# Two searches for a quantile: counting on a second level of kept maxima, and three trials a round in the second search

## The chip, the cores and the metric

One NeuronCore of a Trainium2 chip runs the whole program; the other seven do nothing. The metric is the device time of one execution in microseconds (us). Matrix products run on TensorE (PE in the profile, its weight loads PEld), the rest on VectorE (DVE), ScalarE (ACT) and GpSimd (POOL); SyncE (SP) issues most transfers.

## The reference, cut to what matters

The reference has two blocks, each an attention and a feed-forward part, over 16 sequences of 256 tokens of width 512 (4,096 tokens). The change touches the last part alone, a feed-forward of 2,048 hidden neurons whose two inputs are rounded to 8-bit integers and whose two weight matrices are rounded to -1, 0 or 1:

```
def _quant_act_int8(x):
    amax = jnp.maximum(jnp.quantile(jnp.abs(x), 1.0 - 0.005), EPS)
    s = QMAX / amax
    q = jnp.clip(jnp.round(x * s), QMIN, QMAX) / s

h = _layernorm(x, ln_g, ln_b)          # 4096 x 512
h = _qlinear(h, w1)                    # quantises h and w1, then the product: 4096 x 2048
h = jax.nn.gelu(h, approximate=False)
out = _qlinear(h, w2)                  # quantises h and w2
```

So two exact quantiles are needed: one over 2,097,152 magnitudes (the normalised input), and one over 8,388,608 (what GELU returns). Each is an order statistic: the value of rank 10,487 from the top (joined with its neighbour above), and the value of rank 41,944 from the top. The gain and the bias of the layer norm are drawn per channel (`ln_b` has a spread of 0.414), so that single neurons answer much more often than others.

## The kernel before, in words

Up to `phase2b3` (line 1085) the kernel computes everything ahead of the last feed-forward; its normalised input stays in on-chip memory as `hid`, 128 partitions (token within a tile) by 32 tiles by 512. While it is made, L1478 keeps in `cand` the eight greatest magnitudes of each segment of 128 (128 segments a partition, 1,024 columns). Then come, one behind the other, with a barrier of all engines between them:

1. `quantile1` (line 1656) finds the first quantile. A sixteen-round search fixes two bits of the answer a round. In a round DVE makes three trial values (L1775), counts two of them over the 1,024 columns of `cand` (L1778), ACT counts the third with a Relu (L1710) and a Sign that sums (L1712), PE adds the counts of all partitions (L1728), and DVE picks the greatest trial that still has the rank (L1787, L1789). Beside it ACT turns the first weight matrix into signs (L1705, two thresholds, 2,048 columns at a time, in rounds 1 to 8), PE transposes them (L1554), and DVE writes the integers to `w1T` (L1785). After the rounds `next_above` finds the neighbour above (L1762 to L1769, L1636 to L1640). Then a test: if the eighth, least kept maximum of a segment reached the answer (L1793 to L1797), more might have been left out, and a flag sends DVE and PE through a slow search over all values.
2. `quantise_hidden` rounds `hid` and transposes it to `qT`.
3. `product_tops` (line 1912): in eight steps of 512 tokens PE forms the first product (L1904, 32 groups of sixteen matmuls), ACT applies GELU (L1951) into one of three buffers, SP spills them to memory, and DVE keeps the eight greatest of every segment of 8 tokens by 16 neurons (L1963, 64 a step) in `cand2`, 4,096 columns.
4. `quantile2` (line 1967) finds the second quantile. What enters GELU is an integer times one scale, so the search is over a 17-bit integer, one bit a round: DVE makes the trial (L1601, L2058), ACT takes its GELU (L2035), ACT and DVE count 2,304 and 1,792 columns (L2037, L2061), PE adds (L2013, L2015), DVE decides (L1605, L1608). The second weight matrix is turned into signs, transposed and written to `w2T` beside it (L2031, L1554, L2065).
5. `ffn` (first call) rounds the activations, multiplies them by `w2T` (L2260) and adds the residual (L2335). On the way ACT counts with a Sign (L2279) how many of **all** 8,388,608 activations exceed GELU of the found integer plus a half, and at the end L2349 compares the count with the rank; L2351 writes `flag`.
6. `quantile2_of_all` (line 2074) and a second `ffn` stand behind `when(...)`: each engine loads `flag` and jumps over them if it is 0.

The slow search of step 6 and the test that leads to it, which the change does not touch:

```
dve.tensor_scalar(worse[:, :], bo[0][0][:, 0:1], float(2 * rank - N2), None, ALU.is_ge)   # L2349
...
with eng.Fori(0, NB) as j:                       # L2092: 8 steps
    with eng.Fori(0, FC) as fc:                  # L2093: 16 groups of neurons
        body(j, fc, i * PER + j * FC + fc)
...
pe.wait_ge(counted, before + 1)                  # PE waits for DVE's last instruction of the chunk before
z_product(pe, bz[:, :], Sliced(w1T, fc), qT, 0, j * TB).then_inc(z_full, 1)
...
with act.Fori(0, BITS) as i:                     # 31 bits
```

A chunk there is four matmuls of 512 columns on PE, one GELU of 512 columns on ACT, and on DVE a magnitude, a count that sums and an addition of one column, each waiting for the one before.

Of the kernel before, what the change touches and what calls it, by code (L numbers as in the profile page):

```python
# [114 lines left out]

BITS = 31
# [4 lines left out]
def radix_four():  # L121

    top, sign = 0x7F7FFFFF, 1 << 31
    rows = [[1 << 30, top, top, 0, sign | (top - 1)]]
    for r in range(1, ROUNDS):
        low = BITS - 1 - 2 * r
        rows.append([1 << low, 2 << low, 3 << low, 0, sign | ((2 << low) - 1)])
    return rows


def shape_constants():
# [20 lines left out]
        "c_ibits": np.tile((1 << np.arange(16, -1, -1)).astype(f), (P, 1)),  # L152
# [1372 lines left out]
IBITS = 17  # L1525
# [4 lines left out]
NC2 = NB * (TB // OCT) * 8  # L1530
# [11 lines left out]


WQ = 4
WC = FC * D // WQ
GQ = WC // D

# [10 lines left out]
class Search:  # L1558
# [5 lines left out]
    def __init__(self, nc, es, name, K, integers=False, sems=None):  # L1564
        sbt = lambda n, s, d=F32: es.enter_context(nc.sbuf_tensor(f"{name}_{n}", s, d))

        kind, self.nbits, self.join = (F32, IBITS, ALU.add) if integers else (I32, BITS, ALU.bitwise_or)
        self.cur, self.trial, self.keep = sbt("cur", [P, 1], kind), sbt("trial", [P, 1], kind), sbt("keep", [P, 1], I32)
        self.bits, self.K, self.table = sbt("bits", [P, self.nbits], kind), K, "c_ibits" if integers else "c_bits"
        self.cnt, self.least, self.least1 = sbt("cnt", [P, 1]), sbt("least", [P, 1]), sbt("least1", [1, 1])  # L1570
        self.above, self.ones, self.ident = sbt("above", [P, 1]), sbt("ones", [P, P]), sbt("ident", [P, P])
        self.flag = sbt("flag", [P, 1], I32)
        self.tot = es.enter_context(nc.psum_tensor(f"{name}_tot", [P, 512], F32))
        self.s = {n: sems[f"{name}_{n}"] for n in self.NAMES}

    def as_float(self, a):
        return a[:, :] if self.join == ALU.add else a[:, :].bitcast(F32)
# [16 lines left out]
    def find(self, dve, n, count, rank, unrolled=False):  # L1594
# [60 lines left out]

def quantile1(nc, cand, hid, K, amax, w1, asum, w1T, gam, th, nth):
# [3 lines left out]
    SIGN = {1 + i: i for i in range(2 * WQ)}  # L1660
    TURN = {3 + 2 * k + i: (GQ * k + 2 * i, GQ * k + 2 * i + 1) for k in range(WQ) for i in range(2)}
    with ExitStack() as es:
        sw = es.enter_context(semaphores(nc, "qa_", [f"{q}_{n}" for q in ("q1", "q1s") for n in Search.NAMES] + """w_in quads_in trial_ready
            above_done act_counted counted4 told4 step4 consts halfid_done sums_full tsum_done gamma_done th_done signs_done turn_full turn_taken""".split()))
        fast, slow = Search(nc, es, "q1", K, sems=sw), Search(nc, es, "q1s", K, sems=sw)
        sbt = lambda n, s, d=F32: es.enter_context(nc.sbuf_tensor("q1_" + n, s, d))
        junk, junk2, junk_a, above = sbt("junk", [P, NC1]), sbt("junk2", [P, NC1]), sbt("junk_a", [P, NC1], BF16), sbt("over", [P, NC1])
        eighth, parts = sbt("eighth", [P, 1]), sbt("parts", [P, TILES // 2])
        quads, trial = sbt("quads", [P, ROUNDS * WAYS], I32), sbt("trial4", [P, WAYS], I32)
        cnt4, sel4 = sbt("cnt4", [P, WAYS - 1]), sbt("sel4", [P, WAYS - 1])  # L1670
        W = sbt("w", [P, FC * D])
        sink, tsum, eps = sbt("sink", [P, B], BF16), sbt("tsum", [P, 2]), sbt("eps", [P, 1])
        signs = [[sbt(f"signs{i}{k}", [P, WC], BF16) for k in range(2)] for i in range(2)]
# [4 lines left out]
        as_float = lambda a: a.bitcast(F32)  # L1678

        @block.sync  # L1680
        def _(sp):
            sp.dma_start(quads[:, :], K["c_quads"]).then_inc(sw["quads_in"], 16)
            fast.load(sp)
            sp.dma_start(W[:, :].rearrange("p (c k) -> p c k", c=FC), w1.rearrange("(c p) k -> p c k", p=P)).then_inc(sw["w_in"], 16)
# [3 lines left out]
        def _(act):  # L1688
# [9 lines left out]
            def sign(i):  # L1698
                c, k = divmod(i, 2)
                if i == 0:  # L1700
                    act.wait_ge(sw["w_in"], 16)
                    act.wait_ge(sw["th_done"], 2)
                if c >= 2 and k == 0:
                    act.wait_ge(sw["turn_full"], GQ * (c - 1))
                act.activation(signs[c % 2][k][:, :], W[:, c * WC:(c + 1) * WC], ACT.Sign, bias=(nth, th)[k][:, 0:1]).then_inc(sw["signs_done"], 1)  # L1705

            act.wait_ge(sw["consts"], 1)
            for r in range(ROUNDS):
                act.wait_ge(sw["trial_ready"], r + 1)
                act.activation(above[:, :], cand[:, :], ACT.Relu, bias=as_float(trial[:, WAYS - 1:WAYS])).then_inc(sw["above_done"], 1)  # L1710
# [7 lines left out]
                if r in SIGN:  # L1718
                    sign(SIGN[r])

        @block.tensor
        def _(pe):
            n = Count(pe)
            pe.wait_ge(sw["consts"], 1)
            for r in range(ROUNDS):
# [7 lines left out]
                for g in TURN.get(r, ()):  # L1733
                    k = g // GQ
                    if g == 0:
                        pe.wait_ge(sw["halfid_done"], 1)
                    pe.wait_ge(sw["signs_done"], 2 * (k + 1))
                    if g >= 2:
                        pe.wait_ge(sw["turn_taken"], g - 1)
                    ternary_turn(pe, bturn[g % 2], signs[k % 2], halfid, g % GQ).then_inc(sw["turn_full"], 1)  # L1740
            pe.wait_ge(fast.s["const_in"], n.next(fast.s["const_in"], 32))
            fast.answer_next(pe, n)
            fast.total(n, pe)
# [9 lines left out]
        def _(dve):  # L1753
            n = Count(dve, fast.s["aside"])
            dve.memset(fast.ones[:, :], 1.0)
# [3 lines left out]
            dve.wait_ge(sw["consts"], 1)  # L1759

            def count(i, trial, op):
                dve.tensor_scalar(junk[:, :], cand[:, :], trial, 0.0, op, ALU.add, accum_out=fast.cnt[:, :]).then_inc(fast.s["asked"], 1)  # L1762

            def least_above(found):
                dve.tensor_scalar(junk[:, :], cand[:, :], found, 3e38, ALU.is_le, ALU.mult).then_inc(fast.s["own"], 1)
                dve.wait_ge(fast.s["own"], n.next(fast.s["own"]))
                dve.tensor_tensor(junk[:, :], junk[:, :], cand[:, :], ALU.max).then_inc(fast.s["own"], 1)
                dve.wait_ge(fast.s["own"], n.next(fast.s["own"]))
                dve.tensor_reduce(fast.least[:, :], junk[:, :], AX.X, ALU.min).then_inc(fast.s["asked"], 1)  # L1769
# [21 lines left out]
            fast.next_above(dve, n, count, least_above, rank_above)  # L1791

            dve.tensor_reduce(eighth[:, :], cand[:, :].rearrange("p (k e) -> p k e", e=8)[:, :, 7], AX.X, ALU.max).then_inc(fast.s["own"], 1)  # L1793
            dve.wait_ge(fast.s["own"], n.next(fast.s["own"]))
            dve.tensor_tensor(fast.cnt[:, :], eighth[:, :], fast.cur[:, :].bitcast(F32), ALU.is_ge).then_inc(fast.s["asked"], 1)
            dve.wait_ge(fast.s["told"], n.next(fast.s["told"]))
            dve.tensor_scalar(fast.flag[:, :], fast.tot[:, 0:1], 0.5, None, ALU.is_ge).then_inc(fast.s["flag_done"], 1)  # L1797
            fast.finish(dve, n, amax, (low, high))
            dve.wait_ge(fast.s["flag_done"], 1)
# [112 lines left out]
def product_tops(nc, qT, w1T, gam, amax, zs, Gs, g_d, cand):  # L1912

    with ExitStack() as es:
        bz = [es.enter_context(nc.psum_tensor(f"p7_z{i}", [P, QUAD, TB], F32)) for i in range(2)]
        s = es.enter_context(semaphores(nc, "p7_", ["scale_own", "scale_done", "z_full", "gelu_done", "max_done"] + [f"spilled{i}" for i in range(len(Gs))]))
# [35 lines left out]

        @block.vector
        def _(dve):
# [4 lines left out]
            for j in range(NB):  # L1959
                dve.wait_ge(s["gelu_done"], (j + 1) * NQ4)  # L1960
                for k in range(TB // OCT):
                    c = (j * (TB // OCT) + k) * 8
# [4 lines left out]
def quantile2(nc, cand, K, zs, cut, small, amax, w2, w2T, th, nth, perm):  # L1967

# [3 lines left out]
    assert high == 0  # L1972


    NA = 9 * NC2 // 16
    SIGN = {1 + 3 * c + k: (c, k) for c in range(WQ) for k in range(2)}
    TURN = {2 + 3 * k + i: (GQ * k + 2 * i, GQ * k + 2 * i + 1) for k in range(WQ) for i in range(2)}
    with ExitStack() as es:
        s = es.enter_context(semaphores(nc, "qb_", [f"q2_{n}" for n in Search.NAMES] + ["found", "gelu_done", "trial_ready", "at_done", "signed", "halfid_done", "w_in", "signs_done", "turn_full", "turn_taken"]))
        fast = Search(nc, es, "q2", K, integers=True, sems=s)  # L1980
        junk = es.enter_context(nc.sbuf_tensor("q2_junk", [P, NC2 - NA], BF16))
# [445 lines left out]
```

## Time and profile before

| | us |
|---|---|
| median of three runs | 1516.33 (1514.25 to 1517.3) |
| the profiled execution, its own time | 1514.46 |
| its span in the profile | 1512.7 |
| busy: PE / DVE / ACT / POOL | 1229.6 / 988.5 / 733.8 / 352.1 |
| mean granted TensorE clock (1 is full speed) | 0.89 |

A row of a timeline gives the start, the duration, the engine, the line and operation, what is written from what, and how often; in brackets stands the idle time ahead of it and who ended it. A row of the windows gives a stretch from and to, its length, the busy time of each engine with its number of instructions, the granted clock of TensorE, the busy share of the transfer engines and GB/s.

### The profile page before, as it was taken

How to read it: one execution, taken by the hardware profiler on the slowest of the kernel's cores; microseconds unless marked ns; L12 is line 12 of the kernel's file. 1: busy time of each engine (PE TensorE's matmuls, PEld its weight loads, DVE VectorE, ACT ScalarE, POOL GpSimd, SP SyncE). 2: the span in 40 equal slices, each digit the busy share in tenths (PEclk: the TensorE clock that was granted, in tenths of full speed). 3: DMA queues.
4: the chain of work that ended last, by engine and by line, in shares of the span. 5: the costliest groups of instructions: out<-in, count | busy, mean ns of one | idle time of the engine just before them, and what ended most of it. 6: DMA issues, size and time to landing. Idle time of an engine off the chain costs nothing. (4 is left out here: it accounts for less than half of the span.)

```text
span 1512.7 us, 24622 instructions
## 1 busy us (share of the span) xinstructions
PE 1229.6 (81%) x8796; PEld 868.7 (57%) x8818; DVE 988.5 (65%) x2309; ACT 733.8 (49%) x1129; POOL 352.1 (23%) x339
## 2 busy tenths in 40 slices
PE   6899999999999845999993999992414998254996
PEld 5788888888888735766651556651313443242442
DVE  5567766667766633444433599994766588776873
ACT  3233333333343321456432466663936555587990
POOL 1233333333343230111000276663000000000010
PEclk9999999999999967999997999995555999556998
DMA  6132222221222119688668999933000677114973
GB/s 207 36 111 73 71 78 85 92 95 70 71 76 91 57 56 363 214 292 309 245 235 325 383 335 332 328 140 138 3 1 2 276 303 305 63 56 159 417 286 141
DMA packets 89717, 261.77 MB, mean 173 GB/s; under 512 B 9584, under 2 KB 21008, under 8 KB 81424
## 3 DMA queue, kind: packets, MB, share of 16 engines
q1 hardware_dynamic: 78976, 226.81, 40.0%
q0 software_dynamic: 7664, 32.51, 6.3%
q10 hardware_dynamic: 2976, 1.14, 0.3%
q8 instruction: 58, 0.95, 0.3%
q14 instruction: 43, 0.35, 0.1%
HBM read 155.32 MB, written 105.12 MB: 172 GB/s over the span
## 5 line engine op out<-in xcount | busy, mean ns | idle before, releaser
L921 PEld LDWEIGHTS p_sel<-p_pick,p_xp 128*128 128x128 bf16 x1536 | 89.2, 100 | 59.2 <-issue 34.1
L921 PE MATMUL p_sel<-p_pick,p_xp 128*128 128x128 bf16 x1536 | 100.5, 223 | 25.5 <-DMA p_xp<-xparts 22.5
L1904 PE MATMUL p_z<-qT,w1T 128*128 128x512 bf16 x501 | 111.2, 382 | 3.0 <-PEq L113 2.5
L1059 DVE COPY p_selT<-p_sel 128x512 f32<-128x512 f32 x64 | 44.3, 692 | 104.3 <-PE p_sel L921 104.3
L2236 POOL DMA_DIRECT2D p_y<-residual x8 | 8.4, 1053 | 401.5 <-POOLq L113 341.6
L2260 PE MATMUL p_o<-w2T,p_Gq 128*128 128x512 bf16 x376 | 86.2, 387 | 6.8 <-DVE p_Gq L2317 6.4
L1963 DVE MAX8 cand<-hid 128x8 f32<-128x128 f32 x384 | 74.7, 276 | 23.9 <-ACT hid L1951 23.9
L1904 PEld LDWEIGHTS p_z<-qT,w1T 128*128 128x128 bf16 x512 | 50.3, 98 | 63.8 <-issue 4.2
L1004 ACT ACTIVATE p_selT<-p_sel 128x512 f32<-128x512 f32 x64 | 38.2, 597 | 91.2 <-PE p_sel L921 91.2
L341 PE MATMUL p_M<-p_ctxTh,p_Wkh 128*128 128x256 f32 x256 | 75.8, 296 | 1.9 <-DVE p_Wkl L667 1.9
L341 PE MATMUL p_M<-p_xnTh,p_Wqh 128*128 128x256 f32 x256 | 75.0, 293 | 1.1 <-DVE p_V L740 1.1
L341 PE MATMUL p_M<-p_ctxTl,p_Wkh 128*128 128x256 f32 x256 | 72.9, 285 | 0.0
L341 PE MATMUL p_M<-p_ctxTh,p_Wkl 128*128 128x256 f32 x256 | 72.9, 285 | 0.0
L341 PE MATMUL p_M<-p_xnTh,p_Wql 128*128 128x256 f32 x256 | 72.0, 281 | 0.0
L341 PE MATMUL p_M<-p_xnTl,p_Wqh 128*128 128x256 f32 x256 | 71.9, 281 | 0.0
L2260 PEld LDWEIGHTS p_o<-w2T,p_Gq 128*128 128x128 bf16 x384 | 38.2, 100 | 53.3 <-DVE p_Gq L2317 6.1
L511 ACT ACTIVATE p_qT<-p_M,p_bqT 128x256 f32<-128x256 f32 x64 | 26.9, 471 | 84.0 <-PE p_M L341 84.0
L1253 PE MATMUL p_O<-p_cin,p_eT 128*128 128x512 f32 x128 | 62.4, 614 | 2.2 <-ACT p_eT L1321 2.2
L1951 ACT ACTIVATE hid<-p_z,zs 128x2048 f32<-128x2048 f32 x24 | 47.2, 1967 | 33.0 <-PE p_z L1904 32.8
L1728 PE MATMUL q_tot<-q_cnt,q_ones 128*128 128x4 f32 x32 | 9.2, 359 | 65.1 <-DVE q_junk L1778 33.1
L1235 PE MATMUL p_S<-p_ctxT,p_xnT 128*128 128x256 f32 x256 | 60.8, 380 | 0.2 <-ACT p_xnT L1307 0.2
L962 PE MATMUL p_lay<-p_f,p_inner 64*128 64x512 f32 x208 | 58.5, 638 | 2.8 <-DVE p_stage L1051 2.8
(319 smaller groups left out, 3499.7 us busy)
## 6 DMA issues: line engine op xcount, KB each, us to landing
inter_d<-p_stage SPq DMA_DIRECT2D x64, 512.0 KB, 4.2
p_rows<-inter_d SPq DMA_DIRECT2D x32, 1024.0 KB, 10.0
activations<-hid SPq DMA_DIRECT2D x24, 1024.0 KB, 3.9
p_cin<-in_ctx_dram SPq DMA_DIRECT2D x32, 512.0 KB, 5.3
xparts<-p_parts SPq DMA_DIRECT2D x16, 768.0 KB, 3.2
hid<-activations SPq DMA_DIRECT2D x10, 1024.0 KB, 9.1
p_xp<-xparts SPq DMA_DIRECT2D x3, 3072.0 KB, 25.2
p_xin<-in_x_dram SPq DMA_DIRECT2D x16, 512.0 KB, 4.2
```

Source lines behind the costliest of these rows:

```text
L341: mm = pe.matmul(out, left[a][:, c, lcols], right[e][:, c, rcols], start=(k == 0), stop=(k == len(terms) - 1))
L511: a = act.activation(dst[:, c, :], bM[k][:, (c % 2) * S:(c % 2 + 1) * S], ACT.Identity, bias=bias[:, c:c + 1])
L921: mm = pe.matmul(bsel[u % 2][:, k * P:(k + 1) * P], xp[:, c, tile, r, :], pick[sb % 2][:, tile, :, :].rearrange("p s g -> p (s g)"), start ...
L962: mm = pe.matmul(bank(n, a)[:, :], inner[rows, j, h * P:(h + 1) * P], f2s[i // PAIRS][rows, j % (PAIRS // 2), :], start=True, stop=True)
L1004: act.activation(*picked(q, u), ACT.Copy).then_inc(s["sel_act"], 1)
L1059: dve.tensor_copy(*picked(q, u)).then_inc(s["sel_dve"], 1)
L1235: mm = pe.matmul(bS[:, t * S:(t + 1) * S], xnT[:, c, t * P:(t + 1) * P], ctxT[b % 2][:, c, :], start=(c == 0), stop=(c == C - 1))
L1253: mm = pe.matmul(bO[t][:, :], eT[:, k, t, :], cin[b % CD][:, k, :], start=(k == 0), stop=(k == NT - 1))
L1904: mm = pe.matmul(bank, w1T[:, c, fc * P:(fc + 1) * P], qT[:, c, bass.ds(first, TB)], start=(c == 0), stop=(c == C - 1))
L1951: act.activation(Gs[j % R][:, h * QUAD:(h + 1) * QUAD, :], bz[n % 2][:, :, :], ACT.Gelu, scale=zs[:, 0:1]).then_inc(s["gelu_done"], 1)
L1963: a = dve.max(cand[:, c:c + 8], Gs[j % R][:, :, k * OCT:(k + 1) * OCT])
L2260: mm = pe.matmul(bo[i % 2][t][:, :], Gq[n % QR][:, k, t * P:(t + 1) * P], w2T[:, h * QUAD + k, :], start=(h == 0 and k == 0), stop=(h == N ...
```

## The change

Both searches count on fewer columns. A new function takes, from the eight kept maxima of each segment, the first two of every segment, the eight greatest among the third and fourth of sixteen segments, and the eight greatest among all fifth to eighth:

```diff
+def second_maxima(dve, top, tops, segs):
+    for g in range(segs // GROUP):
+        dve.max(top[:, 2 * segs + 8 * g:2 * segs + 8 * (g + 1)], tops[:, g * GROUP:(g + 1) * GROUP, 2:4])
+    first = 2 * segs + 8 * (segs // GROUP)
+    return dve.max(top[:, first:first + 8], tops[:, :, 4:8])
```

`GROUP` is 16. In `quantile1` this leaves 328 of 1,024 columns, made once at the start (ACT copies the pairs, DVE takes the maxima). In `product_tops` it leaves 168 of 512 columns a step, 1,344 in all (GpSimd copies the pairs, DVE takes the maxima at the end of each step).

```diff
@@ quantile1
-            fast.load(sp)
-            sp.dma_start(W[:, :]..., w1...).then_inc(sw["w_in"], 16)
+            fast.load(sp)
+            for q in range(PIECES):                      # 8 pieces of 1024 columns
+                sp.dma_start(W[:, q * WP:(q + 1) * WP]..., w1[2 * q * P:2 * (q + 1) * P, :]...).then_inc(sw[f"w_in{q}"], 16)
...
-                act.activation(above[:, :], cand[:, :], ACT.Relu, ...)
+                act.activation(above[:, :], top[:, :], ACT.Relu, ...)
...
-                if r in SIGN:
-                    sign(SIGN[r])
+                sign(r // 2, r % 2)                      # 1024 columns in each of the 16 rounds
...
-                    dve.tensor_scalar((junk, junk2)[k][:, :], cand[:, :], ...)
+                    dve.tensor_scalar((junk, junk2)[k][:, 0:NT1], top[:, :], ...)
```

Two transposed pieces follow every second round on PE, and DVE writes one a round. The test of `quantile1` now compares the greatest of all eighth kept maxima of both levels with the answer; it and the neighbour above overlap each other and the last transposed pieces.

```diff
@@ product_tops
+        @block.gpsimd
+        def _(pool):
+            for j in range(NB):
+                pool.wait_ge(s["max_done"], j + 1)
+                pool.tensor_copy(top[:, j, 0:2 * OCTS]..., tops[j % 2][:, :, 0:2]).then_inc(s["pairs_done"], 1)
...
-                    a = dve.max(cand[:, c:c + 8], Gs[j % R][:, :, k * OCT:(k + 1) * OCT])
+                    a = dve.max(tops[j % 2][:, k, :], Gs[j % R][:, :, k * OCT:(k + 1) * OCT])
                 a.then_inc(s["max_done"], 1)
+                dve.wait_ge(s["max_done"], j + 1)
+                second_maxima(dve, top[:, j, :], tops[j % 2], OCTS).then_inc(s["groups_done"], 1)
@@ quantile2
-            for i in range(IBITS):                       # 17 rounds of one trial
-                step(i)
+            for r in range(IROUNDS):                     # 9 rounds: one bit, then two bits a round
+                act.activation(at[:, :], trial[:, 0:IWAYS - 1], ACT.Gelu, bias=nzs[:, :], scale=zs[:, 0:1])
+                for way, (lo, hi) in ACT_COLS.items():   # the middle trial, and a third of the last one
+                    act.activation(out, flat[:, lo:hi], ACT.Sign, ..., accum_out=signed[:, way:way + 1])
+                if r < PIECES:
+                    for k in range(2):
+                        sign(r, k)                       # one piece of 1024 columns a round, both thresholds
...
+                for (way, cols), out in zip(DVE_COLS.items(), (junk, junk2)):      # 1344 and 896 columns
+                    dve.tensor_scalar(out[:, 0:cols], flat[:, 0:cols], at[:, way:way + 1], 0.0, ALU.is_ge, ALU.add, ...)
+                if r >= 2:
+                    for t in (2 * (r - 2), 2 * (r - 2) + 1):
+                        turned_out(t)
```

The transfers of the second weight matrix become eight of 512 KB through two buffers, instead of four of 1,024 KB through one. `quantile2` has no test of its own, before or after: the count in `ffn` is the only one. `ffn` and `quantile2_of_all` are as before.

## Rows read from the trace of the kernel before

**Rows 1.** Windows of the stages of the last feed-forward.
```profile
1044.40:1128.42 84.02, 26.16 (x171) 22.90 (x171) 63.88 (x150) 53.41 (x66) 0.00 (x0) 0.50 0.15 53
...
1167.00:1283.00 116.00, 111.21 (x501) 50.25 (x512) 87.99 (x451) 65.04 (x34) 0.00 (x0) 0.98 0.68 281
...
1296.65:1378.93 82.28, 31.61 (x196) 28.43 (x196) 57.26 (x122) 59.39 (x59) 0.00 (x0) 0.50 0.15 52
1378.93:1512.70 133.77, 112.91 (x503) 50.98 (x514) 82.96 (x95) 95.72 (x82) 16.13 (x15) 0.92 0.72 283
```
**Rows 2.** Timeline of DVE, end of the first `ffn`: the test.
```profile
1501.39 0.16 DVE L2351 TENSOR_TENSOR flag<-p_worse,small 128x1 int32<-128x1 f32 x1
```
**Rows 3.** Timeline of DVE, `quantile1`: the first trial, a late round, the answer.
```profile
1046.25 0.17 DVE L1775 TENSOR_TENSOR q_trial<-q_cur,q_quads 128x5 int32<-128x5 int32 x1 [1.39 <-DMA q_quads<-in_c_quads_dram]
...
1111.39 0.17 DVE L1775 TENSOR_TENSOR q_trial<-q_cur,q_quads 128x5 int32<-128x5 int32 x1
1111.59 1.28 DVE L1778 TENSOR_SCALAR_CACHE_REDUCE q_junk<-cand,q_trial 128x1024 f32<-128x1024 f32 x1
...
1112.79 1.27 DVE L1778 TENSOR_SCALAR_CACHE_REDUCE q_junk<-cand,q_trial 128x1024 f32<-128x1024 f32 x1
1113.99 0.08 DVE L1778 DVE_READ_ACCUMULATOR q_junk<-cand,q_trial 128x1 f32 x1
1114.82 0.16 DVE L1787 SCALAR_TENSOR_TENSOR q_sel<-q_tot,q_trial 128x4 f32<-128x4 f32 x1 [0.74 <-PE q_tot L1728]
...
1115.21 0.17 DVE L1775 TENSOR_TENSOR q_trial<-q_cur,q_quads 128x5 int32<-128x5 int32 x1
...
1119.03 0.15 DVE L1628 COPY q_above<-q_cur 128x1 f32<-128x1 f32 x1
```
**Rows 4.** Timeline of PE, the sum of the same late round.
```profile
1114.22 0.56 PE L1728 MATMUL q_tot<-q_cnt,q_ones 128*128 128x4 f32 x2 [3.26 <-DVE q_junk L1778]
```
**Rows 5.** Timeline of ACT, `quantile1`: the wait for the weights, and a count.
```profile
1060.20 2.00 ACT L1705 ACTIVATE q_signs<-q_w,nth 128x2048 bf16<-128x2048 f32 x1 [5.62 <-issue]
...
1079.13 1.13 ACT L1710 ACTIVATE q_over<-cand,q_trial 128x1024 f32<-128x1024 f32 x1
1080.29 1.06 ACT L1712 ACTIVATE q_junk_a<-q_over 128x1024 bf16<-128x1024 f32 x1
```
**Rows 6.** Transfers of `quantile1`, median us to landing.
```profile
q_w<-in_L_ffn_w_dram SPq DMA_DIRECT2D x1, 4096.0 KB, 14.5
q_ident<-in_c_ident_dram SPq DMA_DIRECT2D x1, 64.0 KB, 1.8
```
**Rows 7.** Timeline of DVE, one round of `quantile2`.
```profile
1369.61 0.16 DVE L1601 TENSOR_TENSOR q_trial<-q_cur,q_bits 128x1 f32<-128x1 f32 x1
...
1370.44 2.08 DVE L2061 TENSOR_SCALAR_CACHE_REDUCE q_junk<-cand,q_at 128x1792 bf16<-128x1792 f32 x1 [0.49 <-ACT q_at L2035]
...
1374.03 0.22 DVE L1608 COPY_PREDICATED_SCALAR q_cur<-q_keep,q_trial 128x1 f32 x1 [0.15 <-DVE q_keep L1605]
1374.29 0.16 DVE L1601 TENSOR_TENSOR q_trial<-q_cur,q_bits 128x1 f32<-128x1 f32 x1
```
**Rows 8.** Timeline of DVE, the last maxima of `product_tops`.
```profile
1283.05 12.45 DVE L1963 MAX8 cand<-hid 128x8 f32<-128x128 f32 x64 [1.36 <-ACT hid L1951]
```
**Rows 9.** Groups by line (busy us, mean ns): work of 512 columns.
```profile
L1904 PE MATMUL p_z<-qT,w1T 128*128 128x512 bf16 x501 | 111.2, 382 | 3.0 <-PEq L113 2.5
L1004 ACT ACTIVATE p_selT<-p_sel 128x512 f32<-128x512 f32 x64 | 38.2, 597 | 91.2 <-PE p_sel L921 91.2
L1785 DVE TENSOR_SCALAR w1T<-q_turn 128x512 bf16<-128x512 f32 x16 | 10.3, 683 | 0.0
L2335 DVE SCALAR_TENSOR_TENSOR p_y<-p_o,p_coef,p_y 128x512 f32<-128x512 f32 x32 | 21.8, 743 | 17.5 <-PE p_o L2260 9.9 <-DMA p_y<-residual 7.6
```
**Rows 10.** Timeline of PE's weight loads, start of `ffn`, low clock.
```profile
1385.24 0.15 PEld L2260 LDWEIGHTS p_o<-w2T,p_Gq 128*128 128x128 bf16 x1 [0.28 <-issue]
1385.67 0.15 PEld L2260 LDWEIGHTS p_o<-w2T,p_Gq 128*128 128x128 bf16 x1 [0.28 <-issue]
```

More of the change, by code:

```diff
@@ L127, in radix_four, with radix_four_integers @@
         rows.append([1 << low, 2 << low, 3 << low, 0, sign | ((2 << low) - 1)])
+    return rows
+def radix_four_integers():
+    rows = [[1 << 16, 1 << 16, 1 << 16, 0]]
+    for r in range(1, IROUNDS):
+        low = 1 << (IBITS - 1 - 2 * r)
+        rows.append([3 * low, 2 * low, low, 0])
     return rows
@@ L1609, in step @@
             dve.wait_ge(own, n.next(own))
-        if unrolled:
-            for i in range(self.nbits):
-                step(i)
-        else:
-            n.loop(0, self.nbits, step)
+        n.loop(0, self.nbits, step)
     def answer_next(self, pe, n):
@@ new lines, in _ @@
+            dve.tensor_copy(fast.above[:, :], found).then_inc(own, 1)
+            dve.wait_ge(own, n.next(own))
+            dve.wait_ge(sw["least_told"], 1)
+            dve.tensor_reduce(fast.least1[:, :], fast.tot[0:1, 0:P], AX.X, ALU.min).then_inc(sw["spread_asked"], 1)
+            for g in range(ROUNDS - 2, 2 * PIECES):
+                turned_out(g)
+            dve.wait_ge(sw["spread_told"], 1)
+            dve.tensor_copy(fast.least[:, :], fast.tot[:, 0:1]).then_inc(own, 1)
+            dve.wait_ge(own, n.next(own))
@@ L1964, in _, with quantile2 @@
                 a.then_inc(s["max_done"], 1)
-def quantile2(nc, cand, K, zs, cut, small, amax, w2, w2T, th, nth, perm):
+                dve.wait_ge(s["max_done"], j + 1)
+                second_maxima(dve, top[:, j, :], tops[j % 2], OCTS).then_inc(s["groups_done"], 1)
+def quantile2(nc, top, K, zs, cut, small, amax, w2, w2T, th, nth, perm):
     rank, _, low, high = quantile_ranks(N2)
[L1972 to L1977, printed above, removed]
+    assert high == 0 and IROUNDS == PIECES + 1
+    NA = NT2 // 3
+    DVE_COLS = {0: NT2, 2: NT2 - NA}
+    ACT_COLS = {1: (0, NT2), 2: (NT2 - NA, NT2)}
@@ new lines, in _ @@
+            for r in range(IROUNDS):
+                pe.wait_ge(s["step4"], 2 * r + 1)
+                pe.matmul(tot[:, 0:IWAYS], ones[:, :], offs[:, :], start=True, stop=False)
+                pe.wait_ge(s["act_counted"], 2 * (r + 1))
+                pe.matmul(tot[:, 0:IWAYS], half[:, :], signed[:, :], start=False, stop=False)
+                pe.wait_ge(s["counted"], 2 * (r + 1))
+                pe.matmul(tot[:, 0:IWAYS], ones[:, :], cnt[:, :], start=False, stop=True).then_inc(s["told"], 1)
+                if r >= 1:
+                    turns(r - 1)
@@ L2041, in _ @@
-            for i in range(IBITS):
-                step(i)
+                    act.wait_ge(s[f"w_in{q % 2}"], 16 * (q // 2 + 1))
+                    if q >= 2:
+                        act.wait_ge(s["turn_full"], 2 * (q - 1))
+                act.activation(wsigns[q % 2][k], wc[q % 2][:, :], ACT.Sign, bias=(nth, th)[k][:, 1:2]).then_inc(s["signs_done"], 1)
+            for r in range(IROUNDS):
+                act.wait_ge(s["trial_ready"], r + 1)
+                if r >= 1:
+                    act.wait_ge(s["counted"], 2 * r)
+                act.activation(at[:, :], trial[:, 0:IWAYS - 1], ACT.Gelu, bias=nzs[:, :], scale=zs[:, 0:1]).then_inc(s["at_done"], 1)
+                act.wait_ge(s["at_done"], r + 1)
+                for way, (lo, hi) in ACT_COLS.items():
+                    out = junk_a[:, 0:hi] if lo == 0 else junk_a[:, hi:2 * hi - lo]
+                    act.activation(out, flat[:, lo:hi], ACT.Sign, bias=at[:, way:way + 1], scale=-1.0, accum_out=signed[:, way:way + 1]).then_inc(s["act_counted"], 1)
+                if r < PIECES:
+                    for k in range(2):
+                        sign(r, k)
@@ L2067, in _ @@
-            fast.find(dve, n, count, rank - P * NA // 2, unrolled=True)
-            dve.tensor_scalar(below[:, :], fast.cur[:, :], 0.5, None, ALU.add).then_inc(s["found"], 1)
-            dve.wait_ge(s["gelu_done"], n.next(s["gelu_done"]))
+            dve.memset(ones[:, :], 1.0)
+            dve.memset(cnt[:, :], 0.0)
+            dve.memset(signed[:, :], 0.0)
+            dve.memset(offs[:, 0:1], 0.0)
+            for way, (lo, hi) in ACT_COLS.items():
+                dve.memset(offs[:, way:way + 1], 0.5 * (hi - lo))
@@ L2360, in feed_forward @@
     with ExitStack() as e2:
-        cand = e2.enter_context(nc.sbuf_tensor("cand2", [P, NC2], F32))
-        product_tops(nc, qT, w1T, gam, amax1, zs, Gs, g_d, cand)
-        quantile2(nc, cand, K, zs, cut, small, amax2, w2, w2T, th, nth, perm)
+        top = e2.enter_context(nc.sbuf_tensor("top2", [P, NB, BT2], F32))
+        product_tops(nc, qT, w1T, gam, amax1, zs, Gs, g_d, top)
+        quantile2(nc, top, K, zs, cut, small, amax2, w2, w2T, th, nth, perm)
     ffn(nc, "p8_", Gs, spare, perm, g_d, w2T, gam, amax2, gf, x3_d, out_d, check=(cut, small, quantile_ranks(N2)[0], flag))
```

282 lines of the change are left out of this document (159 added, 123 removed).

## The prediction

> **What bounds the kernel now.** I first cut the span into its stages [rows 1]. The change touches nothing before 1,044.4 us. Of the rest, 84.0 us are `quantile1` and 82.3 us `quantile2`, and there PE is busy for a third of the time at the low clock (granted 0.50): these are chains of short steps, each engine waiting for another. `product_tops` (116.0 us) is bound by PE, 111.2 us busy at 0.98; `ffn` (133.8 us) by PE too. Then the two searches' rounds, from trial to trial: 3.82 us in `quantile1` [rows 3], 4.68 us in `quantile2` [rows 7]. Last the test at the end of `ffn` [rows 2]: it writes `flag`, and behind it nothing large runs, the span ending 11 us later. So `flag` was 0, and the second search over all values is not in this time. Everything below hangs on whether it stays 0.
>
> **The searches, part by part.** *A round of `quantile1`.* DVE's two counts start 1.20 us apart [rows 3]; by the two sizes that the trace has (1.28 us for 1,024 columns, 2.08 for 1,792 [rows 3, 7]) a column costs 1.04 ns, so 328 columns take 0.48 us, two 0.96. ACT needs 1.16 us from Relu to Sign [rows 5]; at 0.85 ns a column (1.13 us at 1,024, 2.00 at 2,048 [rows 5]) that falls to 0.57, its Sign with the sum to about 0.58, and it starts 0.26 us after the trial: done at 1.4 us, behind DVE's 1.25. PE's sum and its hand-over are 0.68 us (0.56 of it work [rows 4]), select and reduce 0.39 [rows 3]: 2.48 us. The half-size signs (1.06 us) fit into ACT's idle time, the 0.63 us write of `w1T` into DVE's. Sixteen rounds are 39.7 us, and the thresholds in the first two cost some 3 us: 42.7, against 72.8 from 1046.25 to 1119.03 [rows 3]. In that difference lies the wait for the 4 MB of weights, which land 14.5 us after issue [rows 6] and hold ACT idle 5.6 us [rows 5]; a first piece of 512 KB lands in 3 to 4. The end, 9.4 us from the answer at 1119.03 [rows 3] to the stage's end [rows 1], falls to 6.1: three passes over 328 columns save 2 us, the overlapped test 1.6, and one pair of transposes (1.9 us) lies between the neighbour's two steps on PE. The second maxima at the start (nine MAX8, 1.4 us) lie beside the load of the trial table, on which DVE waits 1.4 us today. **Saved: 33 us.**
>
> *`quantile2`.* A trial starts its count 0.66 us later (0.83 [rows 7] less one instruction); counts of 1,344 and 896 columns are 1.53 and 1.07; from round 2 two writes of `w2T` stand, each 0.63 (0.68 [rows 9] less 0.05 of overlap), ahead of the wait for the sum, which is ready by then; select and reduce 0.39: 4.9 us. ACT with a GELU, two Signs and two pieces of weights needs 4.5, so DVE sets it. Seven rounds at 4.9 and two at 4.5 make 43.6 us, against 17 x 4.68 = 79.6. The last two transposed pieces come after the answer: +1.0. The smaller wait for the table: -0.7. **Saved: 35.7 us.**
>
> *`product_tops`.* Five MAX8 a step (four of 32, one of 256 inputs) and a wait are 0.9 us, from 0.195 us for 128 inputs [rows 8]. DVE idles 1.36 us a step [rows 8], which hides seven of the eight; the last shows, +0.9. GpSimd's copy of the pairs runs beside the next step; after the last it could show up to 2 us. If the idle time were short by as much again, it would be 0.5 us a step, 4 us.
>
> Together: 33 + 35.7 - 0.9 = 68 us. Bounds: 0.3 us a round either way in the one and 0.5 in the other give 57 to 77. That alone makes 1446.5 from the profiled execution's 1514.5 and 1448 from the median, 1.9 us above it.
>
> **The part that decides: what is kept.** The profile does not hold the values, but the reference fixes them, so I counted. With its inputs, the integers that enter GELU have 41,999 values at 2,043 or more and 41,863 at 2,044 or more; the rank is 41,944, so 2,043 is right. Before, eight a segment are kept, 524,288 values, and 12 of the 41,999 are left out: 41,987 are still enough, the search ends at 2,043, and the test counts 41,863 above, under the rank: `flag` 0, as [rows 2] and the end of the span say. After, 172,032 are kept. The large values are not spread evenly: in one tile of 128 tokens one neuron passes 2,043 for 59 of them. So of the 4,096 groups of sixteen segments 85 have more than eight such third and fourth maxima, up to 28 of 32, and lose 513; 10 of the 1,024 blocks have more than eight fifth to eighth ones and lose 104. With the 12 that is 629, and 41,370 kept ones are under the rank. The search goes down to 2,039, and the test counts 42,483 at 2,040 or more, over the rank: **`flag` is 1**. In `quantile1` no group has more than 4 of 8 and no partition more than 1, so its test stays quiet.
>
> **Its price.** The slow search makes 31 x 8 x 16 = 3,968 chunks, in a strict chain, since PE waits for DVE's last instruction of the chunk before. A chunk:
> - PE, four matmuls of 512 columns. At the low clock one follows the other by 0.43 us [rows 10], and the last needs 0.16 more to its end (382 ns less 111.2 / 501 = 222 [rows 9]): 1.88. At the high clock, 4 x 0.222 + 0.16 = 1.05. I take the low one: PE is busy for under a half, as in the two searches, granted 0.50 with 31 and 38% [rows 1].
> - ACT, 0.60 [rows 9]. DVE, magnitude 0.74 [rows 9], a sum over 512 columns 0.75 (1.28 less 512 x 1.04 ns [rows 3]), the addition 0.16 as the smallest instructions have.
> - Hand-overs: count's end to select is 0.75 us with 0.56 of PE in it [rows 3, 4], so 0.1 each; three, and two within DVE at 0.03: 0.36.
> - Register arithmetic and branches, which no row shows in such a loop. Below: nothing, they run ahead of the waits. Above: each of some 16 in the chain, at the 0.12 us by which one more sequencer instruction stretches a gap (0.15 against 0.03 [rows 7]): 1.9. I take two to three, 0.3, the gaps being mostly covered by the other engines' work.
>
> Sum: 1.88 + 0.60 + 0.74 + 0.75 + 0.16 + 0.36 + 0.3 = 4.8 us; 3,968 of them are 19,046 us. Between 31 rounds and 248 outer steps I add 155. The second `ffn` takes about as long as the first, 133.8 us [rows 1], with one DVE pass more: 135. So 1,448 + 19,046 + 155 + 135 = **20,784 us**. Ends: 3.5 us a chunk (high clock, hand-overs of 0.04) gives 15,600; 6.4 gives 27,100.
>
> The Trainium skill (Advanced Engine Details and Errata, Control Flow Timing) gives a compare-and-branch about 108 ns. By it three on the path of a chunk would be an estimated 0.32 us, next to the 0.3 taken; no row here shows one.
>
> **Rivals.**
> - *The kept set is enough* (the other side). Place: L2349. It needs no more than 55 values lost, where I count 629. For it: nothing in the trace, only that my count could mistake the order of tokens or neurons. Against: the same count, with eight a segment, gives the `flag` 0 that the trace shows. Time: 1,448 (1,439 to 1,460). Chance 0.10.
> - *The clock is high in the slow search.* PE then needs 1.05 instead of 1.88: 4.0 us a chunk, 17,500. Against: 0.50 with PE as busy. Chance 0.10, inside the range.
> - *Each jump back waits for its code.* A small transfer needs 1.8 us to land [rows 6]; one a chunk in the chain gives 6.6 us, 27,900. Against: the loop bodies are 4 to 11 instructions. Chance 0.05. The Trainium skill (Runtime: NRT & Kernel Launch, Instruction fetch mechanics) says that a taken branch stalls when its target is outside the two pages held; bodies this short should be inside, and no row shows it.
>
> **How the numbers follow.** Forecast, low clock: 0.75; the rivals 0.10, 0.10 and 0.05. The predicted time is that of the likeliest. 15,400 to 27,200 covers the forecast and the high clock, with about 0.05 left for surprises of either. A measurement of this kernel can tell about 0.2% from no change. Faster is the first rival, 0.09, with 0.01 for no change; slower 0.90.
>
> **What would show it.** In the profile after: `q2s_z` matmuls of L1904's kind with 3,968 x 4, GELUs of 512 columns 4.8 us apart, granted clock near 0.5, two calls of `ffn`. Ahead of them the old stages at 51 and 46 us instead of 84 and 82. A span near 1,446 with nothing behind `flag` would prove the count wrong; chunks of under 3.5 or over 6.4 us the price.

## The result and the profile after

| | before | after |
|---|---|---|
| median of four runs each, us | 1515.55 (1514.25 to 1517.3) | 19443.14 (19439.98 to 19444.66) |
| ratio, with its 95% interval | | 12.826 (12.807 to 12.845) |
| span of the profiled execution, us | 1512.7 | 19438.2 |
| instructions in it | 24,622 | 144,875 |
| mean granted clock of PE | 0.890 | 0.533 |

The change made the kernel 12.8 times slower. The page's costliest groups (line, engine, operation, count; then busy us and mean ns of one; then the engine's idle time before them and what ended it) show where the time is:

```profile
span 19438.2 us, 144875 instructions
...
PEclk9975555555555555555555555555555555555556
...
L1960 PE MATMUL q2s_z<-qT,w1T 128*128 x15872 | 7480.2, 627 | 10271.8 <-DVE q2s_cnt L2238 10250.8
L2234 DVE SCALAR_TENSOR_TENSOR hid<-hid 128x512 f32<-128x512 f32 x3968 | 2745.9, 692 | 11134.9 <-ACT hid L2211 11134.9
L2211 ACT ACTIVATE hid<-q2s_z,zs 128x512 f32<-128x512 f32 x3968 | 2726.0, 687 | 15157.3 <-PE q2s_z L1960 15157.3
...
L2236 DVE TENSOR_SCALAR_CACHE_REDUCE q2s_junk<-hid,q2s_trial 128x512 bf16<-128x512 f32 x3968 | 2961.3, 746 | 139.2
L2238 DVE TENSOR_TENSOR q2s_cnt<-q2s_cnt,q2s_part 128x1 f32<-128x1 f32 x3968 | 632.2, 159 | 137.8
```

`q2s` is the slow search over all values. Its 3,968 chunks ran, 15,872 matmuls, and each engine's idle time is put down to the engine ahead of it in the chunk: a ring. DVE's timeline at the end of the first `ffn` gives the moment at which the two kernels part; its first row answers to [rows 2]:

```profile
1431.78 0.16 DVE L2443 TENSOR_TENSOR flag<-p_worse,small 128x1 int32<-128x1 f32 x1
1437.94 0.17 DVE L2224 MEMSET q2s_ones<- 128x128 f32 x1 [6.00 <-DMA q2s_ident<-in_c_ident_dram]
```

The flag is written 69.6 us earlier than the 1501.39 of [rows 2], and then the slow search starts, where before the kernel ended. Of the 69.6 us, 1.5 were there before the changed part began: DVE's first instruction of `quantile1` starts at 1042.90, in the kernel before at 1044.41, and the code up to there is the same in both. The other 68.1 us lie in the changed part. So the searches gained what they were meant to gain, and everything lost lies behind the flag. One chunk of the slow search, on all engines:

```profile
10000.63 0.16 DVE L2238 TENSOR_TENSOR q2s_cnt<-q2s_cnt,q2s_part 128x1 f32<-128x1 f32 x1
...
10000.96 1.89 PE L1960 MATMUL q2s_z<-qT,w1T 128*128 x4 [2.60 <-DVE q2s_cnt L2238]
...
10002.88 0.69 ACT L2211 ACTIVATE hid<-q2s_z,zs 128x512 f32<-128x512 f32 x1 [3.80 <-PE q2s_z L1960]
10003.60 0.69 DVE L2234 SCALAR_TENSOR_TENSOR hid<-hid 128x512 f32<-128x512 f32 x1 [2.81 <-ACT hid L2211]
10004.33 0.75 DVE L2236 TENSOR_SCALAR_CACHE_REDUCE q2s_junk<-hid,q2s_trial 128x512 bf16<-128x512 f32 x1
...
10005.12 0.16 DVE L2238 TENSOR_TENSOR q2s_cnt<-q2s_cnt,q2s_part 128x1 f32<-128x1 f32 x1
```

From one addition to the next it is 4.49 us, and nothing overlaps: 1.89 + 0.69 + 0.69 + 0.75 + 0.16 are 4.18, the gaps between them 0.31. The windows (core 0: us, then busy us of PE, PEld, DVE, ACT, POOL, then the granted clock, DMA share and GB/s) of `quantile1`, of `quantile2` up to its answer, of nearly half the slow search, and of the second `ffn`; the first two stand against 84.02 and 82.28 us of [rows 1]:

```profile
1042.90:1093.10 50.20, 25.53 (x169) 22.55 (x169) 39.91 (x161) 38.41 (x75) 0.00 (x0) 0.50 0.26 89
...
1262.06:1308.22 46.16, 27.70 (x174) 25.63 (x175) 37.49 (x88) 39.44 (x61) 0.00 (x0) 0.50 0.28 93
...
1460.00:10000.00 8540.00, 3586.19 (x7620) 975.60 (x7620) 3057.53 (x7663) 1303.93 (x1898) 0.00 (x0) 0.50 0.00 0
...
19300.00:19438.00 138.00, 115.41 (x512) 49.70 (x512) 118.75 (x114) 33.73 (x17) 14.06 (x13) 0.93 0.90 365
```

The new rounds, DVE's timeline: first `quantile1`, trial to trial 2.44 us against 3.82 in [rows 3] (and two bits in both; the 3.82 is a round before without a transposed piece, nine of the fifteen took 4.18 to 4.26), then `quantile2`, 4.95 us for two bits against 4.68 for one in [rows 7]:

```profile
1082.33 0.17 DVE L1807 TENSOR_TENSOR q_trial<-q_cur,q_quads 128x5 int32<-128x5 int32 x1
1082.53 0.55 DVE L1810 TENSOR_SCALAR_CACHE_REDUCE q_junk<-q_top,q_trial 128x328 f32<-128x328 f32 x1
...
1084.38 0.16 DVE L1824 SCALAR_TENSOR_TENSOR q_sel<-q_tot,q_trial 128x4 f32<-128x4 f32 x1 [0.21 <-PE q_tot L1764]
...
1084.77 0.17 DVE L1807 TENSOR_TENSOR q_trial<-q_cur,q_quads 128x5 int32<-128x5 int32 x1
```
```profile
1298.32 0.23 DVE L2142 TENSOR_SCALAR q_trial<-q_steps,q_cur 128x4 f32<-128x4 f32 x1
1299.09 1.61 DVE L2146 TENSOR_SCALAR_CACHE_REDUCE q_junk<-top,q_at 128x1344 bf16<-128x1344 f32 x1 [0.54 <-ACT q_at L2108]
...
1301.69 1.28 DVE L2126 TENSOR_SCALAR w2T<-q_turn 128x512 bf16<-128x512 f32 x2
...
1303.27 0.23 DVE L2142 TENSOR_SCALAR q_trial<-q_steps,q_cur 128x4 f32<-128x4 f32 x1
```

### The profile page after: what moved, and what is told of

Read it like the earlier page. It is cut to its first block and busy times, and to the rows that moved or that the text cites. A ratio compares the mean times of both kernels' runs of the same rounds, so it can differ in the third digit from the quotient of the medians.

```text
span 19438.2 us, 144875 instructions
## 1 busy us (share of the span) xinstructions
PE 8842.2 (45%) x25248; PEld 2957.2 (15%) x25248; DVE 7466.0 (38%) x18476; ACT 3458.5 (18%) x5125; POOL 369.2 (2%) x362
## 5 line engine op out<-in xcount | busy, mean ns | idle before, releaser
L1960 PE MATMUL q2s_z<-qT,w1T 128*128 x15872 | 7480.2, 627 | 10271.8 <-DVE q2s_cnt L2238 10250.8
L2234 DVE SCALAR_TENSOR_TENSOR hid<-hid 128x512 f32<-128x512 f32 x3968 | 2745.9, 692 | 11134.9 <-ACT hid L2211 11134.9
L2211 ACT ACTIVATE hid<-q2s_z,zs 128x512 f32<-128x512 f32 x3968 | 2726.0, 687 | 15157.3 <-PE q2s_z L1960 15157.3
L1960 PEld LDWEIGHTS q2s_z<-qT,w1T 128*128 x15872 | 2024.9, 128 | 15701.6 <-issue 14917.1
L2236 DVE TENSOR_SCALAR_CACHE_REDUCE q2s_junk<-hid,q2s_trial 128x512 bf16<-128x512 f32 x3968 | 2961.3, 746 | 139.2
L2238 DVE TENSOR_TENSOR q2s_cnt<-q2s_cnt,q2s_part 128x1 f32<-128x1 f32 x3968 | 632.2, 159 | 137.8
L2236 DVE DVE_READ_ACCUMULATOR q2s_junk<-hid,q2s_trial 128x1 f32 x3968 | 330.4, 83 | 0.0
L2352 PE MATMUL p_o<-w2T,p_Gq 128*128 128x512 bf16 x768 | 175.0, 388 | 26.2 <-DVE p_Gq L2413 20.5
L2028 DVE MAX8 p_tops<-hid 128x8 f32<-128x128 f32 x384 | 74.7, 277 | 19.8 <-ACT hid L2008 19.8
```

Of the source, the lines that this page charges most:

```text
L1960: mm = pe.matmul(bank, w1T[:, c, fc * P:(fc + 1) * P], qT[:, c, bass.ds(first, TB)], start=(c == 0), stop=(c == C - 1))
L2028: a = dve.max(tops[j % 2][:, k, :], Gs[j % R][:, :, k * OCT:(k + 1) * OCT])
L2211: act.activation(g, bz[:, :], ACT.Gelu, scale=zs[:, 0:1]).then_inc(gelu_done, 1)
L2234: dve.scalar_tensor_tensor(mag, g, -1.0, g, ALU.mult, ALU.max).then_inc(step_own, 1)
L2236: dve.tensor_scalar(junk[:, :], mag, trial, 0.0, op, ALU.add, accum_out=part[:, :]).then_inc(step_own, 1)
L2238: dve.tensor_tensor(slow.cnt[:, :], slow.cnt[:, :], part[:, :], ALU.add).then_inc(counted, 1)
```

## The experiments

The trace shows that the flag rose, not why. My theory: more than 55 of the 41,999 values at 2,043 or more are missing from the kept ones (41,999 less the rank of 41,944). Its rival: the new search (three trials, offsets, a GELU with a bias) ends on a wrong integer whatever is kept. Then there is the price of the chain.

**1. All but the flag.** The changed kernel with a test that never fires:
```
- dve.tensor_scalar(worse[:, :], bo[0][0][:, 0:1], float(2 * rank - N2), None, ALU.is_ge)
+ dve.tensor_scalar(worse[:, :], bo[0][0][:, 0:1], float(N2), None, ALU.is_gt)
```


> The changed kernel whose test at the end can never fire, so that flag stays 0 and the second scale is taken from the search's own answer (2,039 instead of 2,043); nothing else differs. My theory: all that the search parts save is still there, and all of the loss stands behind the flag: the flag is written 69.6 us earlier in the changed kernel's trace than before, so about 1,446 us (1,444 to 1,449), a ratio of 0.954 to the kernel before. Rival (a part of the loss lies in the searches or in what they leave to the first ffn, such as late transposes): above 1,455.

Measured: 1448.36 us (1445.45 to 1448.9, four runs), ratio 0.9547 (0.9527 to 0.9567) to the kernel before, which had a median of 1518.51 beside it. The searches' gain is whole, 70 us, and nothing of the loss is in them.

**2. `quantile1` alone.** The kernel before with the changed `quantile1` (L1656 of before, with its second maxima and its weights in pieces), `product_tops` and `quantile2` left as they were:
```
- cand[:, :] counted in every round (1,024 columns), TURN / SIGN tables of rounds
+ top[:, :] counted in every round (328 columns), sign(r // 2, r % 2), turns(r)
```


> The kernel before with the changed quantile1 alone (second maxima, first pieces of weights, one sign a round, overlapped test); product_tops and quantile2 as before. My theory: 33 to 34 us less than before, 1,482 us (1,480 to 1,484), and a round of 2.44 us as in the changed kernel. Rival (quantile1's own test fires too, or part of what it saves is given back in product_tops, whose first weights now come later): 1,490 or more, or far above 1,515 where the slow search of quantile1 runs.

Measured: 1482.54 us (1481.0 to 1486.37), ratio 0.9776 (0.975 to 0.9802), beside the same 1518.51. By the medians, 36 of the 70 us are here, and the other 34, from this kernel to experiment 1, in `product_tops` and `quantile2`. The traces are finer, since they leave out what lies ahead: `quantile1` takes 50.2 us here and in the changed kernel, 84.0 before, so 33.8 (33 predicted). In this kernel's trace `product_tops` takes 162.9 us against 161.0 before, with the same code; these are single executions, and whether a part of the gain is given back there stays open. The part is free of the fault, and its gain is clear of noise, though with 0.9802 at the end of its interval not clearly over 2%.

**3 and 4. On either side of 55.** Another kept set in `product_tops`: the first three of each segment, then the eight greatest among the fourth and fifth of every 8 segments, then those among the sixth to eighth of every 16 (44 values lost by my count) or of every 32 (58 lost). Three trials, offsets and GELU are as in the change.
```
- BT2 = 2 * OCTS + 8 * (OCTS // GROUP) + 8
+ FIRST, G34, G58 = 3, 8, 16        # and 3, 8, 32 in the second
+ BT2 = FIRST * OCTS + 8 * (OCTS // G34) + 8 * (OCTS // G58)
...
+ for g in range(OCTS // G34):
+     dve.max(top[:, at:at + 8], tops[:, g * G34:(g + 1) * G34, FIRST:FIRST + 2])
...
+ for g in range(OCTS // G58):
+     dve.max(top[:, at:at + 8], tops[:, g * G58:(g + 1) * G58, FIRST + 2:8])
```


> The changed kernel with another kept set of product_tops: the first three of each segment, the eight largest of the fourth and fifth of every 8 segments and of the sixth to eighth of every 16, 2,304 columns instead of 1,344. By my count of the reference's values it leaves out 44 of the 41,999 values at 2,043 or more, where 55 may be missing. My theory (the flag rises exactly where over 55 are lost): flag 0, and with counts of 2,304 columns in place of 1,344 about 1,461 us (1,453 to 1,472). Rival (the three-trial search, its offsets or its GELU with a bias, ends on a wrong integer whatever is kept): 19,450 us.

> The kernel that leaves out 44 values (2,304 columns) with the sixth to eighth maxima taken of every 32 segments instead of 16: 2,176 columns, of which my count loses 58 of the values at 2,043 or more, three over the 55 that may be missing. My theory (a sharp bound at 55): flag 1, the slow search runs, about 19,450 us (19,400 to 19,500). Rival (a few values more do not matter, what makes the flag rise is the kept set of the change by something else): 1,458 us.

Measured: 1462.05 us (1461.1 to 1463.43), ratio 0.9634 (0.9614 to 0.9654), with 44 lost; 19460.92 us in one run with 58 lost, with the slow search in its trace:

```profile
L1961 PE MATMUL q2s_z<-qT,w1T 128*128 x15872 | 7478.0, 627 | 10274.2 <-DVE q2s_cnt L2251 10253.2 <-issue 14.2 <-DVEq L2236 6.8
```

Both came within 11 us of the expectation. The two kernels differ in the size of one group. By the count, fourteen values of 8.4 million are the difference between 1,462 and 19,461 us, so the cause is the kept set and the rival falls: with the same three-trial search the flag stays down when enough is kept. The runs show on which side of the test a kernel falls; the integers that the searches end on stand in no trace.

**5. Only the third and fourth kept whole.** They lose 513 of the 629; the blocks of fifth to eighth lose 104.
```
+ FIRST, G34, G58 = 2, 4, 64
```


> The changed kernel with the third and fourth maxima all kept (the eight largest of every 4 segments, which are all eight of them) and the fifth to eighth as in the change, 2,112 columns: my count loses 116 instead of 629. My theory: still flag 1, since the blocks of fifth to eighth maxima alone lose 104, so about 19,450 us. Rival (the groups of third and fourth maxima alone, which lose 513 of the 629, are the cause): flag 0 and about 1,457 us.

Measured: 19452.66 us in one run. Mending the group that loses most isn't enough.

**6 and 7. The chain of a chunk.** First without the magnitude, then with six matmuls more behind the four (`g` is GELU's output):
```
- dve.scalar_tensor_tensor(mag, g, -1.0, g, ALU.mult, ALU.max).then_inc(step_own, 1)
- dve.wait_ge(step_own, before * 2 + 1)
- dve.tensor_scalar(junk[:, :], mag, trial, 0.0, op, ALU.add, accum_out=part[:, :]).then_inc(step_own, 1)
+ dve.tensor_scalar(junk[:, :], g, trial, 0.0, op, ALU.add, accum_out=part[:, :]).then_inc(step_own, 1)
```
```
  z_product(pe, bz[:, :], Sliced(w1T, fc), qT, 0, j * TB).then_inc(z_full, 1)
+ for _k in range(6):
+     pe.matmul(bfill[:, :], w1T[:, 0, 0:P], qT[:, 0, 0:TB], start=True, stop=True)
```


> The changed kernel whose slow search compares GELU's output itself and not its magnitude, so one DVE instruction of 0.69 us and one wait less a chunk; the part left out is the magnitude. My theory (each chunk is one chain in which nothing overlaps): 3,968 x 0.73 us less, about 16,550 us (16,400 to 16,700), chunks of 3.76 us. Rival (register work or branches lie hidden under the chain and come out when it gets shorter): a part of it stays, 17,000 us or more.

> The changed kernel with six matmuls of 512 columns more on PE behind the four of each chunk, into a bank of their own that nobody reads; they run while ACT and DVE work on the chunk. They make PE busy for most of the chunk. Theory (the clock follows how busy PE is): the granted clock rises to 1.0, the four matmuls take 1.05 us instead of 1.89, a chunk 3.65 us and the whole about 16,150 us. Rival (the clock stays at 0.50 and six more matmuls of 0.43 us, 2.6 us, just fit into PE's idle time): 19,440 us, or some more where they don't fit. At 0.50 clock and a delay of the next chunk: up to 19,900.

Measured, one run each: 16553.15 us without the magnitude, 2,890 less than the changed kernel's 19443.14, where 3,968 x 0.73 is 2,897. A chunk takes 3.76 us instead of 4.49. All of it came back, so nothing lies hidden under the chain at this length. With the six matmuls: 16081.59 us, 3,362 less, though each chunk has two and a half times the matmuls. The windows of both in the same stretch of the slow search, first without the magnitude, then with more matmuls:

```profile
1455.00:10000.00 8545.00, 4280.00 (x9097) 1158.48 (x9098) 2080.82 (x6881) 1556.06 (x2265) 0.00 (x0) 0.50 0.00 0
```
```profile
1455.00:10000.00 8545.00, 5473.84 (x23426) 2276.18 (x23426) 3770.86 (x9443) 1609.93 (x2339) 0.00 (x0) 1.00 0.00 0
```

And a chunk of the second:

```profile
10001.20 0.16 DVE L2241 TENSOR_TENSOR q2s_cnt<-q2s_cnt,q2s_part 128x1 f32<-128x1 f32 x1
...
10001.53 1.03 PE L1960 MATMUL q2s_z<-qT,w1T 128*128 x4 [1.31 <-DVE q2s_cnt L2241]
...
10002.41 1.46 PE L2205 MATMUL q2s_fill<-qT,w1T 128*128 128x512 bf16 x6
10002.61 0.69 ACT L2214 ACTIVATE hid<-q2s_z,zs 128x512 f32<-128x512 f32 x1 [2.95 <-PE q2s_z L1960]
...
10004.84 0.16 DVE L2241 TENSOR_TENSOR q2s_cnt<-q2s_cnt,q2s_part 128x1 f32<-128x1 f32 x1
```

The granted clock is 1.00 (2.4 GHz) in place of 0.50, the four matmuls take 1.03 us in place of 1.89, the six run beside ACT and DVE, and the chunk takes 3.64 us. The first four matmuls of the slow search still took 1.88 us; from the third chunk on they take 1.03. The rival (clock stays low) falls.

**8 and 9. A version that beats both.** The large values come in runs: one neuron passes 2,043 for 59 of the 128 tokens of a tile. If the groups for fourth and fifth maxima take every eighth segment, the segments of such a run fall into different groups.
```
- dve.max(top[:, at:at + 8], tops[:, g * G34:(g + 1) * G34, FIRST:FIRST + 2])
+ dve.max(top[:, at:at + 8], tops[:, g::OCTS // G34, FIRST:FIRST + 2])
+ FIRST, G34, G58 = 3, 8, 64      # sixth to eighth: of every 64 segments
+ NA = NT2 // 2                   # ACT counts half of the last trial's columns, not a third
```


> As the kernel that leaves out 44, but the groups of the fourth and fifth maxima take every eighth segment, so that the segments of one tile of tokens lie in different groups, the sixth to eighth come from blocks of 64, and ACT counts half of the columns: 2,112 columns, of which my count loses 32 values. My theory: flag 0 and about 1,455 us (1,449 to 1,462), the best version of this change so far. Rival (the search is wrong whatever is kept): 19,450 us. Rival (reading every eighth segment makes the maxima slower): over 1,462.

> The kernel with the spread groups once more, beside the next one on the same chip: 1,456 us (1,452 to 1,460), ratio 0.960.

Measured: 1456.15 us (1455.52 to 1458.57), ratio 0.960 (0.9578 to 0.9622), and again 1454.44 us, ratio 0.9603 (0.9578 to 0.9628). This is the change as it should have been: 2,112 columns instead of 1,344, 4% under the kernel before, and some 8 us over experiment 1, which takes its second scale from the wrong integer. They are the price of a kept set that suffices. Against experiment 3 three things changed at once (the stride, the block of the sixth to eighth maxima, ACT's share), and the 6 us between the two are not split among them. That the stride saves the values follows from experiment 4: there groups without it, beside finer blocks of sixth to eighth (32 segments), lose 58, and the slow search runs. From trial to trial a round of `quantile2` is now 5.92 us instead of 4.95, in nine rounds up to 8.7 us:

```profile
1295.23 0.23 DVE L2155 TENSOR_SCALAR q_trial<-q_steps,q_cur 128x4 f32<-128x4 f32 x1
...
1301.15 0.23 DVE L2155 TENSOR_SCALAR q_trial<-q_steps,q_cur 128x4 f32<-128x4 f32 x1
```

The stride costs nothing: eight maxima over 16 inputs take 0.79 us with it and 0.80 without (experiment 3).

**10. The clock in a search.** Experiment 9 with five matmuls more behind each sum of `quantile1`, on an operand that DVE first fills (a memset of 0.48 us):
```
  turns(r)
+ for _ in range(5):
+     pe.matmul(bbusy[:, :], busy[:, 0:P], busy[:, :], start=True, stop=True)
```


> The kernel with the spread groups, and in quantile1 five matmuls of 512 columns more behind each round's sum and transposes, into a bank that nobody reads. They keep PE busy while DVE counts. Theory (the clock follows how busy PE is, and a round waits for PE's sum): the granted clock of the stage rises from 0.50 to near 1.0, the sum of 0.56 us falls by about 0.25, 16 rounds give back 3 to 4 us, less about 1 us lost while the clock is still low: 1,452 to 1,454 us. Rival (the clock stays at 0.50): five matmuls of 0.43 us are 2.15 us and fill more than the 1.9 us in which PE has nothing to do, so each round gets longer by 0.3 us or more and the whole ends at 1,461 us or above.

Measured: 1455.03 us (1454.16 to 1457.12), ratio 0.9603 (0.9579 to 0.9627): the same as experiment 9 beside it. Windows of the middle of the stage, experiment 9 and then this one:

```profile
1062.00:1090.00 28.00, 16.89 (x119) 14.76 (x116) 24.38 (x94) 25.69 (x45) 0.00 (x0) 0.50 0.01 1
```
```profile
1062.00:1090.00 28.00, 23.30 (x185) 13.67 (x187) 26.01 (x99) 26.50 (x49) 0.00 (x0) 1.00 0.01 2
```

The clock rose and the rounds fell from 2.44 to 2.24 us, PE's sum from 0.59 to 0.39. But between 1052 and 1062 it was still 0.53 on the mean, and one round at the end of that stretch took 3.08. From the stage's first instruction to the answer joined with its neighbour it is 47.8 us against 49.4. Twelve rounds at the high clock gave back 2.4 us and the end of the stage 0.6; the rounds at the low clock cost 0.8 and the memset 0.5. So 1.6 us are left of the 2 to 3 that I had expected after the loss, and `product_tops` behind it took 163.0 us against 162.1; the medians can't show so little. The sum was shortened by 0.20, not 0.25, and the memset had no term.

## Why the prediction was right, and where its numbers were off

- **What is kept decides: right.** The forecast was `flag` 1 by counting the reference's values, and the profile could not have given it. By the count, the kernels that lose 32 and 44 end at about 1,460 us, those that lose 58, 116 and 629 at over 19,400; the bound between lies where the count puts it, at 55. That it is 55 exactly was not tried closer.
- **The searches' saving: right.** 68.1 us in the changed part, 68 predicted. `quantile1`: a round 2.44 (2.48 predicted), first trial to answer 42.4 (42.7), the stage 50.2 (51). `product_tops`: 0.9 longer (0.9). `quantile2` up to its answer: 46.2 (46), a round 4.95 (4.9). Its nine rounds took 44.6 us, where the prediction has 43.6; seven at 4.9 and two at 4.5 are 43.3, and the second round took 5.36, with DVE waiting 1.37 for ACT's GELU of the trial. The rival that the kept set is enough had given 1,448, and experiment 1 measured 1448.36 with the flag held down.
- **The price of a chunk: mis-sized.** 4.49 us, 4.8 predicted. Term by term:

| term | predicted | measured |
|---|---|---|
| PE, four matmuls at the low clock | 1.88 | 1.89 |
| ACT, GELU of 512 columns | 0.60 | 0.69 |
| DVE, magnitude | 0.74 | 0.69 |
| DVE, count; addition | 0.75; 0.16 | 0.75; 0.16 |
| hand-overs | 0.36 | 0.31 |
| registers and branches | 0.30 | 0 |

The term that was furthest off is the last, which I had bounded between 0 and 1.9 us: the lower end was right. The address and wait arithmetic of a chunk runs while the engine waits for its neighbours; the longest gap, DVE to PE, is 0.17 us. The gap of 2.60 us on PE ends with DVE's addition and not with PE's own issue, and experiment 6, which shortens the chain by 0.73 us, uncovers nothing either. The Trainium skill (Advanced Engine Details and Errata, Control Flow Timing) gives a compare-and-branch about 108 ns, and by it I had an estimate of 0.32 us a chunk. No run here times a branch by itself; what the trace shows is that within a chunk none lay on the path. ACT's term was off the other way, a copy in [rows 9] standing for a GELU. The kernel before had a GELU of its own, of 2,048 columns in 1.967 us (L1951); less 1,536 columns at 0.85 ns [rows 5], that gives an estimate of 0.66.
- **Between rounds: mis-sized.** I took 155 us, and it is 44. A turn of the outer loop inside a round adds nothing: the chunk behind it takes 4.489 us like every other. The 30 boundaries between rounds add 1.23 us the first time and 1.46 or 1.47 each of the other 29. Here a part of the path is the sequencer's own work: behind the sum, PE stands idle for 0.48 us with nothing that it waits for (0.24 the first time; why the first is shorter stays open):

```profile
2589.17 0.58 PE L1596 MATMUL q2s_tot<-q2s_cnt,q2s_ones 128*128 128x1 f32 x2 [3.01 <-DVE q2s_cnt L2242]
2590.23 1.89 PE L1960 MATMUL q2s_z<-qT,w1T 128*128 x4 [0.48 <-issue]
```

- **The clock.** It is 0.50 through the slow search, as forecast. That rival's mechanism was right in its price, though: with the clock high, a chunk is 0.85 shorter (4.49 to 3.64), where 1.88 less 1.05 had said 0.83.
- **Code for the jumps back: no sign of it.** A chunk needs 4.49 us from the first to the last, and between 1,445 and 19,290 us the trace has no packet of any transfer, code among them. The Trainium skill (Runtime: NRT & Kernel Launch, Instruction fetch mechanics) has a taken branch stall when its target is outside the two pages held. The trace agrees with it for bodies this short.

The sum with what was measured: flag at 1,432, 6 until the slow search starts, 3,968 x 4.489 = 17,812, 44 between the rounds, 4 from the last chunk to the second `ffn` and 140 for that: 19,438, the span. The prediction was 1,341 us too high; 0.311 us a chunk make 1,234 of it and the boundaries 111, and the small rest has the other sign.

## What to carry to other kernels

A search over a thinned set is as good as the tail of its data: count on the real inputs how many values each stage of thinning loses, and against what allowance, before any instruction is priced. Where a fall-back is 12 times the kernel, 14 values decide, and every other term is small beside them. Values that come in runs along one axis want groups taken across it, which gave flag 0 here with fewer columns (2,112) than contiguous groups (2,304); contiguous ones with 2,176 fell back.

## What the runs showed of the hardware that was not expected

- Matmuls whose result nobody reads made a chain 17% faster: 16,082 against 19,443 us. With four matmuls a chunk PE stayed at a granted 0.50 (1.2 GHz), in the changed kernel and in the one without the magnitude; with ten it ran at 1.00 (2.4 GHz), and the four that count took 1.03 us in place of 1.89.
- The same in `quantile1` was worth 0.20 us a round, and nothing that the medians show: a clock is worth only what PE's part of the chain is, here 0.59 of 2.44 us, and the rounds ahead of its rise and the filling of the operand took half of it back.
- Register arithmetic and two nested loops of bodies this short cost nothing within a chunk or between two of them (3,720 inner turns and 217 outer ones of 4.489 us), beside chains of other engines' work. Between two rounds, where PE alone goes on from its sum to its next matmuls, 0.48 us of it show.
